# A 97-row score contraction, another engine for batch 1's key rounding, and another order of copies, memsets and loads in the front part

## The diff under test

- The score contraction uses 97 rows of `keys` and `q_quad` instead of 128: one row of ones instead of 32. The ones of g 0 and 1 of batch 0 (one partition) are set by two VectorE memsets ahead of the first norm; three small DMAs, early on SyncE's queue, copy them to the other places, instead of a GpSimd memset and one 750 KB copy.
- Batch 1's high key parts are rounded by ScalarE, right from PSUM, beside the full copy that it already made. GpSimd no longer rounds them and subtracts (key_l) earlier. GpSimd's memsets of the ones in the values come before the first norm.
- SyncE copies batch 1's keys in two pieces (g 0 and 1, then g 2), each as soon as its low parts are there: 24 issues for 12. The load of context 2 now stands after batch 0's copies, that of context 3 (the third context load on SyncE's queue after the first batch's) after batch 1's.
- Context 2 is rounded by ScalarE at units 9, 12 and 15 (1, 7 and 9 before), context 3 from unit 21 on (15 before), and batch 2's keys are projected at steps 13, 16 and 19 (7, 11 and 15 before).

```diff
@@ -61,6 +61,8 @@
     SR = 3 * QR
+    KS = SR + 1
+    PIECES = ((0, 2), (2, 3))
     MT = HQ // P
@@ -83,11 +85,11 @@
     ROW_STEPS = {0: (16, 21), 1: (7, 10), 2: (7, 11)}
-    KEY_STEPS = {0: (7, 11, 15), 1: (1, 4, 7)}
+    KEY_STEPS = {0: (13, 16, 19), 1: (1, 4, 7)}
     VALUE_STEPS = {0: (None, None, 4), 1: (5, 10, 11), 2: (5, 9, 11)}
...
-    CTX_UNITS = {1: (2, 0), 7: (2, 1), 9: (2, 2), 15: (3, 0), 24: (3, 1), 27: (3, 2)}
+    CTX_UNITS = {9: (2, 0), 12: (2, 1), 15: (2, 2), 21: (3, 0), 24: (3, 1), 27: (3, 2)}
     MISC_FROM = 7
@@ -425,7 +426,7 @@
-            return 16 * 3 * (QUADS * (b // 2 + 1) - (b + 1) % 2 * QUADS // 2)
+            return 16 * 3 * (QUADS * (b // 2 + 1) + (b % 2 * (len(PIECES) - 1) * QUADS or -QUADS // 2))
@@ -472,11 +473,12 @@
             def copy_keys(b):
-                sp.wait_ge(k_l_ready, NG * b)
-                if b >= 2:
-                    sp.wait_ge(scored, units_of(b - 2))
-                for g in range(QUADS):
-                    copy_key_rows(b, g, slice(0, KT), k_copied[b % 2])
+                for first, end in PIECES if b == 1 else ((0, NG),):
+                    sp.wait_ge(k_l_ready, NG * (b - 1) + end)
+                    if b >= 2:
+                        sp.wait_ge(scored, units_of(b - 2))
+                    for g in range(QUADS):
+                        copy_key_rows(b, g, slice(GT * first, GT * end), k_copied[b % 2])
@@ -493,19 +495,20 @@
+            sp.wait_ge(first_ones_ready, 2)
+            for k, first in ((0, 2), (1, 0), (1, 2)):
+                sp.dma_start(keys[SR:KS, k, first:first + 2].bitcast(F32), keys[SR:KS, 0, 0:2].bitcast(F32)
+                             ).then_inc(ones_copied, 16)
+
             for g in range(NG):
-                if g == NG - 1:
-                    load_ctx(2)
                 sp.wait_ge(first_l_ready, g + 1)
...
-            sp.wait_ge(first_ones_ready, 2)
-            sp.wait_ge(key_ones_ready, 1)
-            sp.dma_start(keys[SR:P, 1].bitcast(F32), keys[SR:P, 0].bitcast(F32)).then_inc(ones_copied, 16)
+            load_ctx(2)
+            copy_keys(1)
             load_ctx(3)
-            copy_keys(1)
             for n in range(4):
@@ -556,10 +559,6 @@
-            def key_ones():
-
-                nc.gpsimd.memset(keys[SR:P, 0, 2:4].bitcast(F32), 1.0).then_inc(key_ones_ready, 1)
-
             def value_ones(k):
@@ -580,6 +579,7 @@
                 pool.wait_ge(k_h_ready, i + 1)
+                pool.wait_ge(k_full_ready, i + 1)
                 nc.gpsimd.tensor_tensor(out=key_l[b % 2][:, tiles].rearrange("c t p -> c (t p)"),
@@ -599,11 +599,10 @@
             nc.gpsimd.memset(zero[:], 0.0).then_inc(consts_ready, 1)
+            for k in range(2):
+                value_ones(k)
             pool.wait_ge(consts_ready, 4)
             root(0, slice(0, TILES))
-            pool.wait_ge(ln_rstd[0], 1)
-            key_ones()
-            pool.wait_ge(key_ones_ready, 1)
             pool.wait_ge(query_w_loaded, 16)
@@ -614,21 +613,16 @@
             spread_quads(0)
-            pool.wait_ge(q_quad_ready, 1)
-            value_ones(0)
             for n in range(2):
...
             for g in range(NG):
-                split_high(1, g)
-            value_ones(1)
+                split_low(1, g)
             nc.gpsimd.tensor_tensor(out=wk_h[:], in0=wk_rows, in1=zero[0:CR].to_broadcast([CR, D]), op=ALU.add
...
             ctx_low(2, 0)
-            for g in range(NG):
-                split_low(1, g)
             ctx_low(2, 1)
@@ -676,6 +670,10 @@
                         act.wait_ge(k_l_ready, i - NG + 1)
+                    if b == 1:
+                        nc.scalar.activation(key_h[1][:, GT * i:GT * i + GT],
+                                             prep_bank[j][:, 0:CK].rearrange("c (t p) -> c t p", p=KP),
+                                             ACT.Copy).then_inc(k_h_ready, 1)
                     nc.scalar.activation(key_full[:, i % NG], prep_bank[j][:, 0:CK], ACT.Copy
@@ -685,8 +683,8 @@
                         act.wait_ge(scored, units_of(b - 2))
-                    nc.scalar.activation(q_quad[b % 2][SR:P].rearrange("p g n -> p (g n)")[:, first * P:end * P],
-                                         prep_bank[j][0:P - SR, 0:(end - first) * P], ACT.Copy).then_inc(rows_placed, 1)
+                    nc.scalar.activation(q_quad[b % 2][SR:KS].rearrange("p g n -> p (g n)")[:, first * P:end * P],
+                                         prep_bank[j][0:KS - SR, 0:(end - first) * P], ACT.Copy).then_inc(rows_placed, 1)
@@ -844,8 +842,8 @@
                 dve.wait_ge(max_transposed, count("row", j))
-                nc.vector.tensor_copy(q_quad[b % 2][SR:P].rearrange("p g n -> p (g n)")[:, first * P:end * P],
-                                      prep_bank[j][0:P - SR, 0:(end - first) * P]).then_inc(rows_placed, 1)
+                nc.vector.tensor_copy(q_quad[b % 2][SR:KS].rearrange("p g n -> p (g n)")[:, first * P:end * P],
+                                      prep_bank[j][0:KS - SR, 0:(end - first) * P]).then_inc(rows_placed, 1)
@@ -978,16 +976,16 @@
-                nc.vector.memset(keys[SR:P, 0, g].bitcast(F32), 1.0).then_inc(first_ones_ready, 1)
+                nc.vector.memset(keys[SR:KS, 0, g].bitcast(F32), 1.0).then_inc(first_ones_ready, 1)
             nc.vector.memset(neg_max[:].bitcast(F32), 0.0).then_inc(neg_zeros_ready, 1)
-            first_key_ones(0)
+            for g in range(2):
+                first_key_ones(g)
             dve.wait_ge(x_loaded, 16)
...
                 norm_apply(0, t, xn[:, t], x_nat[:, t])
-            first_key_ones(1)
             dve.wait_ge(key_w_loaded, 16)
@@ -1156,11 +1154,10 @@
                     pe.wait_ge(q_quad_ready, b + 1)
-                    if b == 0:
+                    if u == 0:
                         pe.wait_ge(first_ones_ready, 2)
-                        pe.wait_ge(key_ones_ready, 1)
                     else:
-                        pe.wait_ge(ones_copied, 16)
+                        pe.wait_ge(ones_copied, 16 * 3)
                     pe.wait_ge(rows_placed, rows_of(b) - 1 + halves[-1])
@@ -1169,8 +1166,8 @@
                     for g in (2 * n, 2 * n + 1):
-                        last = mm(scores_ps[0:KP, u % 2, n, (g % 2) * QN:(g % 2 + 1) * QN], keys[:, b % 2, g, t],
-                                  q_quad[b % 2][:, g], start=True, stop=True)
+                        last = mm(scores_ps[0:KP, u % 2, n, (g % 2) * QN:(g % 2 + 1) * QN], keys[0:KS, b % 2, g, t],
+                                  q_quad[b % 2][0:KS, g], start=True, stop=True)
                 last.then_inc(scored, 1)
```

More of the change, by code:

```diff
@@ L207, in gated_xattn_moe @@
         consts_ready = sem("consts_ready")
-        key_ones_ready = sem("key_ones_ready")
         first_ones_ready = sem("first_ones_ready")
```

## The computation

```python
...
q = (query @ Wq + bq).reshape(B, Nq, NUM_HEADS, HEAD_DIM).transpose(0, 2, 1, 3)
k = (key @ Wk + bk).reshape(B, Nk, NUM_HEADS, HEAD_DIM).transpose(0, 2, 1, 3)
v = (value @ Wv + bv).reshape(B, Nk, NUM_HEADS, HEAD_DIM).transpose(0, 2, 1, 3)
attn = jnp.einsum('bhqd,bhkd->bhqk', q, k) * SCALE
attn = jax.nn.softmax(attn, axis=-1)
out = jnp.einsum('bhqk,bhkd->bhqd', attn, v)
...
x = x + jnp.tanh(g_xattn[0]) * _L0_xattn_ref(_layernorm(x, axis=-1), ctx_768, ctx_768, ...)
x = x + jnp.tanh(g_ffn[0]) * _L0_ffn_ref(_layernorm(x, axis=-1), ...)
...
```

## The kernel as it stood

| | before |
|---|---|
| time, median of 3 runs (lowest to highest) | 153.34 us (151.93 to 153.41) |
| profiled execution, its own time | 152.68 us |
| its span, slowest core (all cores) | 150.9 us (146.0 to 150.9) |
| TensorE busy | 139.5 us, 92% |
| VectorE, ScalarE, GpSimd busy | 90.1, 82.5, 56.2 us |
| chain that ended last: TensorE, GpSimd, DMA, SyncE's issues | 65%, 11%, 8%, 6% |
| longest wait of TensorE for another's work: score matmuls for the keys' copies | 2.7 us |
| bytes moved by DMA | 17.50 MB |

### Profiler output for the unedited kernel

One profiled execution on the slowest core, in us unless ns is written; L12 is line 12 of the kernel. 1 busy time (PEld: TensorE's weight loads), 2 busy tenths in 40 slices (PEclk: granted clock), 3 DMA queues, 4 the chain that ended last, 5 costly groups with the idle time before them and its releaser, 6 DMA issues.

```text
span 150.9 us, 3760 instructions; the slowest of 8 cores (146.0 to 150.9 us)
## 1 busy us (share of the span) xinstructions
PE 139.5 (92%) x1488; PEld 109.4 (73%) x1488; DVE 90.1 (60%) x193; ACT 82.5 (55%) x141; POOL 56.2 (37%) x71
## 2 busy tenths in 40 slices
PE   6779599699999939999999999999999999999993
PEld 3147476378767627667778778678989889999993
DVE  4677498677978505567650888762373327567441
ACT  3032895526768715575577554647765695037500
POOL 2714039997999805959235001000210000230000
PEclk9999999959999965999999999999999999999999
DMA  4943460899799999999943986000000000000000
GB/s 142 196 141 86 101 163 6 181 205 229 130 139 249 241 266 334 207 239 221 310 174 76 203 208 134 0 0 4 0 4 2 4 0 0 4 2 15 4 0 15
DMA packets 5590, 17.50 MB, mean 116 GB/s; under 512 B 1298, under 2 KB 2882, under 8 KB 5540
## 3 DMA queue, kind: packets, MB, share of 16 engines
q1 hardware_dynamic: 4852, 16.41, 46.7%
q10 hardware_dynamic: 720, 0.85, 2.2%
HBM read 7.15 MB, written 0.11 MB: 48 GB/s over the span
## 4 chain that ended last, share of the span: by engine, by line
PE 65%; POOL 11%; DMA 8%; SPq 6%; ACT 4%; DVE 3%; ACTq 2%; issue 1%; POOLq 0%
PE pv_ps L1187 12%; PE scores_ps L1172 12%; PE prep_ps L1116 9%; PE prep_ps L1270 8%; DMA keys<-key_h 6%; SPq L471 6%; PE prep_ps L1252 5%; PE scores_ps L1252 5%; PE misc_ps L1146 4%; ACT q_mix L727 3%; POOL key_l L583 2%; POOL key_h L575 2%; DMA x_nat<-x_dram 2%; DVE xn L812 2%; POOL val_all L564 2%; ACTq L735 2%
## 5 line engine op out<-in xcount | busy, mean ns | idle before, releaser
L765 ACT ACTIVATE prob_all<-scores_ps 125x896 f32<-125x896 f32 (+1 forms) x54 | 39.9, 751 | 24.8 <-PE scores_ps L1172 22.5
L829 DVE TENSOR_REDUCE part_max<-prep_ps 128x1 f32<-128x500 f32 x61 | 40.4, 674 | 19.3 <-PE prep_ps L1116 19.3
L1172 PE MATMUL scores_ps<-q_quad,keys 128*125 128x224 f32 x192 | 34.1, 293 | 4.2 <-DMA keys<-key_h 2.7
L1172 PEld LDWEIGHTS scores_ps<-q_quad,keys 128*125 128x125 f32 x192 | 28.4, 195 | 8.7 <-DMA keys<-key_h 2.9
L1116 PE MATMUL prep_ps<-key_h,q_h 128*128 128x500 f32 x61 | 27.6, 468 | 0.0
L1187 PE MATMUL pv_ps<-prob_all,val_all 125*32 125x112 f32 x672 | 25.3, 271 | 0.0
L1187 PEld LDWEIGHTS pv_ps<-prob_all,val_all 125*32 125x32 f32 x672 | 15.1, 111 | 9.2 <-issue 6.3
L1116 PEld LDWEIGHTS prep_ps<-key_h,q_h 128*128 128x128 f32 x61 | 11.6, 195 | 4.5 <-issue 2.9
L1146 PEld LDWEIGHTS misc_ps<-query_w,ctx_gelu 97*125 97x125 f32 x80 | 10.9, 195 | 4.2 <-issue 2.0
L1146 PE MATMUL misc_ps<-query_w,ctx_gelu 97*125 97x128 f32 x80 | 11.4, 282 | 1.6 <-ACT val_all L702 1.6
L547 POOL TENSOR_TENSOR q_quad<-q_mix,query_w 96x224 fp32r<-96x224 f32 x16 | 8.5, 561 | 11.2 <-ACT q_mix L727 7.3
(11 more groups left out here) (150 smaller groups left out, 205.4 us busy)
## 6 DMA issues: line engine op xcount, KB each, us to landing
keys<-key_h SPq DMA_DIRECT2D x28, 187.5 KB, 7.5
w<-W_dram SPq DMA_DIRECT2D x8, 512.0 KB, 9.6
keys<-key_l SPq DMA_DIRECT2D x14, 187.5 KB, 7.0
ctx_gelu<-ctxT_dram SPq DMA_DIRECT2D x3, 562.5 KB, 7.2
keys<-keys SPq DMA_DIRECT2D x1, 750.0 KB, 6.5
ctx_gelu<-ctxT_dram SPq DMA_DIRECT2D x3, 187.5 KB, 4.7
keys<-key_h SPq DMA_DIRECT2D x6, 62.5 KB, 2.0
keys<-key_h ACTq DMA_DIRECT2D x6, 62.5 KB, 2.1
```

The source lines that it names most:

```text
L765: nc.scalar.activation(prob_of(u), scores_ps[0:KP, u % 2, n, 0:HALF], ACT.Exp, scale=SCALE).then_inc(exp_done, 1)
L829: nc.vector.reduce_max(part_max[:, m, g:g + 1], prep_bank[j][:, 0:CK], AX_X).then_inc(max_reduced, 1)
L1172: last = mm(scores_ps[0:KP, u % 2, n, (g % 2) * QN:(g % 2 + 1) * QN], keys[:, b % 2, g, t], q_quad[b % 2][:, g], start=True, stop=True)
```

## Expected

TensorE sets the time from about 30 us on, except for one wait for batch 1's keys. Minus 4.9 (keys), minus 0.8 (normalisations), plus 0.7 (roundings), plus 1.9 (context load): minus 3.1, so 150.2 us, range 147.0 to 153.6 us.

## Timing with the edit

Change in run time: +1.8%.

| | before | changed |
|---|---|---|
| time, median (4 runs each) | 153.09 us | 155.0 us (154.61 to 157.48) |
| ratio | | 1.0185, 95% interval 1.0118 to 1.0253 |
| span of the profiled execution, slowest core (all cores) | 150.9 us (146.0 to 150.9) | 152.8 us (148.4 to 152.8) |
| TensorE's longest wait for another's work | 2.7 us, for the keys' copies | 4.4 us, for ScalarE's exponentials |

The changed kernel was measured again beside one of the experiments: 154.98 us (6 runs), ratio 1.0143, interval 1.0079 to 1.0208.

The account below looks back on a forecast made before the run.

Parts of the forecast that it names:

- The cost of batch 3's context load: Load issued behind all 24 key copies, landing at 53 to 56 us, ScalarE asking near 50 us: plus 1.9 us.
- the old hole: TensorE after batch 0, awaiting batch 1's copied keys: 2.6 us idle, then 2.3 us lost at half clock.
- The rival that the prediction named: Copies end 50 us, load lands 56 us, units 22 and 23 held 5 us: about 155 us; slower by over 1%: 0.14.
- The keys of batch 1 in time: Batch 1's key copies end at 47 to 49 us, so TensorE should not wait after batch 0: minus 4.9 us.
- The front: Start up to the first exponential: hardly moves, minus 0.8 us for normalisations, plus 0.7 us for ScalarE roundings.
- the two norms: VectorE's normalisations, 2.77 us beside a long GpSimd memset, get shorter; TensorE's projections fill most of it: minus 0.8 us.
- three more ScalarE roundings: On ScalarE's path to the first exponential, 0.58 us each, idle gaps taking about 1 us: plus 0.7 us.
- Two pieces: Batch 1's key copies on SyncE: 24 issues instead of 12, 0.6 to 0.7 us each, ending at 47 to 49 us.

## Looking back

### Why the prediction was wrong

The main cause of the measured outcome: the change moves two context loads, of 562.5 KB each, behind other DMAs on SyncE's queue, and ScalarE, in program order, waits for them ahead of the exponentials that TensorE needs. With both loads put back and everything else kept, the kernel took 147.2 us beside 154.98 us for the changed one and 153.24 us for the one before.

- **The cost of batch 3's context load, forecast at 1.9 us of idle time and lower clock.** This is the step that failed. The mechanism was right: the load was issued behind all 24 copies, at 47.26 us, landed 6.7 us later, and ScalarE asked for it near 50 us. It then waited 3.8 us, TensorE stood idle for 4.4 us, and behind that TensorE ran at 1.2 GHz for about 9 us and lost 4.6 us more, 9 us in all. By the prediction's own numbers (landing at 53 to 56 us with the median of 7.2 us, at 52 us with the shortest of 4.8 us, a request near 50 us) the wait alone was 3 to 6 us, and 2 us at best; 1.9 us for the wait and the clock together was less than the best case. The loads of the changed kernel took 6.7 to 7.9 us on that core. And a fall of the clock, which had been priced for the old hole, was not priced in full for the new one. The rival that the prediction named (the copies end at 50 us, the load lands at 56 us, two units are held up for 5 us, the clock falls, 155 us) had this mechanism, and 155.0 us was measured. That its number fits is in part luck: the copies ended at 47.2 us and the load landed at 54.0 us, and the rival counted neither batch 2's load nor the gain in the front.
- **Batch 2's context load at unit 9, which the prediction left out.** Its issue moved from 18.97 to 30.00 us, it landed about 7 us later, and unit 9, where ScalarE now asks for it, comes at 37 us: some cores just met it, others waited up to 2.9 us. It is not a small matter: with batch 3's load alone put back the kernel took 151.8 us (ratio 0.9893 to the kernel before), with both 147.2 us (ratio 0.9661). In the one traced execution of the former, its fastest, these waits were 1.5 us at most, so how they add up to the whole difference is not shown. A load that lands within a microsecond of its use on one core is late on another, and the time is that of the slowest of eight.
- **The keys of batch 1 in time, forecast as minus 4.9 us.** Right: their copies were issued by 47.16 us, inside the forecast 47 to 49 us, and TensorE waited for none of them on any core. But a new wait took the old one's place: 4.4 us idle where there had been 2.7 us.
- **The front, forecast at minus 0.1 us.** Too small. (It was minus 0.8 us for the two norms and plus 0.7 us for three more ScalarE roundings.) The first exponential came 2.3 us earlier (25.57 instead of 27.85 us). The two norms fell from 2.77 to 0.60 us once no GpSimd memset ran beside them, and ScalarE's three extra roundings fell into its own idle gaps: its first full copy of batch 1's keys came at 20.21 instead of 21.91 us, behind one of them.
- **97 rows.** The prediction has no term for them, and none was missing: with 128 rows again, and all else as in the changed kernel, it took 155.1 us, and a score matmul has a median of 273 ns with 97 rows, 272 ns with 128.
- **Two pieces.** The prediction took the 24 issues at 0.6 to 0.7 us each and was right (16.4 us for 24, 0.68 us each), but did not see that they start nothing earlier: the last of the keys were ready 4 us before SyncE came to the first piece. With one piece the load behind them was issued at 41.3 us instead of 47.3 us.

What stays open: the two pieces' cost in time, as the kernel with one piece gave no ratio; how the gain of the rest (5.2 to 6.0 us) divides between the keys in time and the front, as no run separates them; and 0.6 us of the difference between the two spans.

### What to carry to other kernels

When a transfer moves back in a queue, look for its first user and for what stands behind that user in program order: the price is the wait, plus the lower clock that can follow an idle TensorE. Price a new hole by the same rows as the old one, with the median landing and not with the shortest, and on the slowest core. Don't cut a copy into pieces unless the first piece can start earlier than the whole; each cut adds issues that all that stands behind them pays for.

### What the runs showed of the hardware

**A VectorE tensor_scalar took up to ten times as long beside unbroken GpSimd work.** `bo_gated` (112x128) took 0.28 to 0.75 us on the eight cores in the kernel before, and 2.73 to 2.84 us on the eight cores in the changed one. The changed kernel's GpSimd and VectorE lines around it:

```profile
43.52 1.25 POOL L593 TENSOR_TENSOR ctx_l<-ctx_gelu,ctx_h 97x500 fp32r<-97x500 f32 x1 [0.35 <-ACT ctx_h L695]
...
43.92 2.73 DVE L1012 TENSOR_SCALAR bo_gated<-later,gate_tanh 112x128 f32<-112x128 f32 x1
...
44.73 1.84 POOL L538 TENSOR_TENSOR q_h<-q_full,query_w 128x448 fp32r<-128x448 f32 x2
```

It starts inside GpSimd's first instruction and ends at 46.65 us, just after the third (46.57 us). The norms of the kernel before did the same: 2.77 us, to 8.38 us, beside a memset that ended at 8.22 us. The Trainium skill, page "SBUF — State Buffer", section "Who interferes with whom", says that a VectorE tensor_scalar in a two-port mode and a GpSimd instruction exclude each other, and the one that comes second blocks until the first is done. The trace fits that it blocks; but the operation lasted through three instructions that followed each other without a gap and not through one, and there the measurement decides. No run here isolates it, and in the kernel before the same operation took only 0.28 us on core 6, though it began, at 47.43 us, inside one GpSimd instruction (to 47.58 us) and the next started at 47.65 us. In the fastest kernel, the one with both loads put back, the operation is a piece of the chain that ended last,

```profile
45.61 2.65 DVE bo_gated L1013
```

which may be a reason why that kernel gained 5.2 to 6.0 us and not the 7.7 us of the hole with its lower clock (5.4 us) and the front (2.3 us); it is not shown.

**The lower clock lasts unequally long.** After 2.7 us of idle time TensorE ran at 1.2 GHz to about 61 us in the kernel before (some 6 us), after 4.4 us to about 65 us in the changed one (some 9 us); after 1.3 us idle in the front (to 26.16 us, on core 3 of the changed kernel) it fell too, to 0.50 from 28 to 30 us, while core 5 after the same wait of 1.3 us kept 1.00 to 34 us. With both loads put back there was no hole, and from 48 to 66 us no fall on any core.

**An issue and its transfer are two things.** SyncE's load at 47.26 us has a row of 0.51 us, and the data landed 6.7 us after its start. The Trainium skill, page "Perfetto Trace Analysis", section "DMA Instruction — HWDGE (DVE, Sync)", says that the profiled window of such an instruction ends with the descriptors and not with the data; the trace agrees. So a full SyncE row says how late the next issue is, and only the landing says when its user can go.
